# A Perceiver block with routed experts on one core: two-part second layer norm, expert weights indexed in SBUF, other places for the router steps

## The edit

The norm's moments and root of the 12 dense tiles are computed inside the pipeline's last steps, group 0 is normalised by VectorE there and turned by TensorE, and two hidden steps stand ahead of the router's first two. The router steps are placed by the work passed. W1 and W2 stay in SBUF and are indexed with the expert's number, which TensorE loads to a register; the row product is turned round (rows stationary, W1 moving), with two transposes and a VectorE copy behind the gelu. The unchanged x of the sorted tiles gets into the payload by one DMA, and the last 6 dense additions of 24 are taken in quarters between the sorted tiles.

```diff
@@ sync
+            sp.wait_ge(a_x2, NT)
+            sp.dma_start(PAY[:, :, P:2 * P], X[:, DENSE:NT, :]).then_inc(pay_ld, 16)
-            def load_weights(t):
-                expert = sp.value_load(OWN[0:1, t:t + 1], min_val=0, max_val=E - 1)
-                sp.dma_start(expert_w1(t), W1[bass.ds(expert, 1), :, :]...)
-                sp.dma_start(expert_w2(t)..., W2[bass.ds(expert, 1), :, :]...)
...
@@ scalar
+            pipeline(act, [(1, evac_xv), (5, evac_probs), (-1, centre), (3, exp_scores), (3, load_root), (5, evac_o), (4, early_root),
+                           (1, evac_last_values)], NT, 4, 6)
             evac_dense(0)
+            act.wait_ge(n2_std, 2)
+            nc.scalar.activation(std2[:, 4 * LATE:NT], std2[:, 4 * LATE:NT], ACT.Sqrt).then_inc(n2_rstd, 1)
@@ gpsimd
-            pool.wait_ge(r_inv, 1)
-            norm_dense(0)
             input_rest(0, 0)
+            pool.wait_ge(r_xn, 4)
             norm_dense(1)
             norm_dense(2)
+            pool.wait_ge(r_inv, 2)
             for t in range(DENSE, NT):
                 normalised(PAY[:, t - DENSE, 0:P], t).then_inc(r_pn, 1)
-                nc.gpsimd.tensor_copy(PAY[:, t - DENSE, P:2 * P], X[:, t, :]).then_inc(pay_x, 1)
@@ tensor
+            def early_turn(t, j):
+                if static(t) and t == NT - 1:
+                    turn_dense(0)
+            pipeline(pe, [(3, await_scores), (6, early_turn), (6, project_out), (3, scores), ...], NT, 4, 6)
...
-            def between():
-                passed[0] += 1
-                if passed[0] % 3 == 1 and passed[0] // 3 + 2 < steps:
-                    router_step(passed[0] // 3 + 2)
-                if passed[0] == 3 * steps - 2:
-                    router_step(steps)
+            due = [ROUND * (k - 1) for k in range(nb + 1)]       # ROUND = 2.4
+            due += [due[nb] + 2.0, due[nb] + 5.6, due[nb] + 10.5]
+            step_next = [2]
+            def between(work):      # 0.75 behind half a hidden step, 0.45 behind a quarter of expand
+                passed[0] += work
+                if step_next[0] <= steps and passed[0] >= due[step_next[0]]:
+                    router_step(step_next[0])
+                    step_next[0] += 1
+            hidden(0, 0, lambda w: None)
             router_step(0)
-            turn_dense(0)
+            hidden(0, 1, lambda w: None)
             router_step(1)
+            def load_experts(n):
+                if not own:
+                    pe.wait_ge(s_own, 1)
+                for t in range(len(own), min(len(own) + n, SLOTS)):
+                    own.append(pe.value_load(OWN[0:1, t:t + 1], min_val=0, max_val=E - 1))
             for u in range(LATE * E):
...
+                if u >= FIRST_LOAD:                              # 17
+                    load_experts(4)
                 expand(u // E, u % E, between)
...
+                last = mm(psum[t % 4][:, 0:F], XST[:, t % 3, :],
+                          w1_s[:, bass.ds(own[t], 1), :].rearrange("p a f -> p (a f)"))
+                last.then_inc(s_h, 1)
+            def turn_hidden(t):
+                pe.wait_ge(s_g, t + 1)
+                for j in range(FC):
+                    last = tr(psum[t % 4][:, F + j * P:F + (j + 1) * P], HST[:, t % 3, j * P:(j + 1) * P])
+                last.then_inc(s_turned, 1)
@@ vector
+            def early_moments(t, j):
+                if static(t) and t == NT - 1:
+                    dve.wait_ge(a_st, 4 * LATE)
+                    moments(n2_std, early, mv=mv2, std=std2)
+            def early_rows(t, j):
+                if static(t) and t == NT - 1:
+                    dve.wait_ge(n2_rstd, 1)
+                    V.reciprocal(rstd2[:, early], std2[:, early]).then_inc(r_inv, 1)
+                    dve.wait_ge(r_inv, 1)
+                    dve.wait_ge(a_tr, NT)
+                    for k in range(4):
+                        V.tensor_scalar(xn[:, 0, k, :], X[:, k, :], mv2[:, k:k + 1, 0], rstd2[:, k:k + 1],
+                                        ALU.subtract, ALU.mult).then_inc(r_xn, 1)
+            def evac_hidden(t):
+                dve.wait_ge(s_turned, t + 1)
+                wait_reuse(dve, s_y, t - 2)
+                V.tensor_copy(HTS[:, t % 3, :], psum[t % 4][:, F:2 * F]).then_inc(s_ht, 1)
+            for u in range(LATE * E - HELD):                     # HELD = 6
+                add_kept(u // E, u % E)
+            for t in range(SLOTS + 1):
+                if t < SLOTS:
+                    evac_hidden(t)
+                if t:
+                    add_rows(t - 1)
+                u = LATE * E - HELD + t // 4
+                if u < LATE * E:
+                    add_kept(u // E, u % E, [t % 4])
```

More of the change, by code:

```diff
@@ L221, in group_of @@
             return sum(t >= g for g in GROUPS[1:])
[L223 to L238, removed]
         TURNED = {2: 1, 7: 2}
-        def wave_of(t):
-            return sum(t >= w for w in WAVES[1:])
+        ROUND = 2.4
+        FIRST_LOAD = 17
+        HELD = 6
         XST = xn[:, 0, 0:3, :]
         HST = xg[:, :, :].rearrange("p a c -> p (a c)")[:, 0:3 * F].rearrange("p (t f) -> p t f", t=3)
+        HTS = QT[:, 0:3 * F].rearrange("p (t f) -> p t f", t=3)
         CNT, CUM, FULL = (QKR[:, k, :, :].rearrange("p a t -> p (a t)")[:, 0:E * SORTED]
@@ L440, in perceiver_block @@
         sent = sem("sent")
-        ld_w = [sem(f"ld_w{k}") for k in range(len(WAVES) - 1)]
+        pay_ld = sem("pay_ld")
+        s_turned = sem("s_turned")
+        s_ht = sem("s_ht")
         ld_row = [sem(f"ld_row{k}") for k in range(len(GROUPS) - 1)]
@@ L566, in _ @@
             sp.dma_start(w2_s[:, :, :, :], W2.rearrange("e (j f) c -> f e j c", f=P)).then_inc(ld_ffn, 16)
+            sp.wait_ge(a_x2, NT)
+            sp.dma_start(PAY[:, :, P:2 * P], X[:, DENSE:NT, :]).then_inc(pay_ld, 16)
             def store(g):
                 sp.dma_start(out_tiles[:, bass.ds(g * 4, 4), :], X[:, bass.ds(g * 4, 4), :]).then_inc(st_out, 16)
-            sp.wait_ge(s_own, 1)
-            def load_weights(t):
-                expert = sp.value_load(OWN[0:1, t:t + 1], min_val=0, max_val=E - 1)
[L577 to L586, removed]
             sp.wait_ge(sent, 16 * SORTED)
@@ L590, in _ @@
                 sp.dma_start(dst, rows_in[a * P:z * P, :].rearrange("(k p) c -> p k c", p=P)).then_inc(ld_row[k], 16)
-            for t in range(16, SLOTS):
-                load_weights(t)
             for g in range(LATE):
@@ L767, in evac_o, with load_root, early_root @@
                 nc.scalar.activation(SO[:, j, :], psum[7][:, 0:P], ACT.Copy).then_inc(a_so, 1)
[L769 to L779, removed]
+            def load_root(t, j):
+                if static(t) and t == NT - 1:
+                    nc.scalar.activation(warm[:, 1:2], warm[:, 1:2], ACT.Sqrt)
+            def early_root(t, j):
+                if static(t) and t == NT - 1:
+                    act.wait_ge(n2_std, 1)
+                    nc.scalar.activation(std2[:, 0:4 * LATE], std2[:, 0:4 * LATE], ACT.Sqrt).then_inc(n2_rstd, 1)
             def evac_dense(u):
@@ L785, in evac_dense @@
                 nc.scalar.activation(XH[:, u * 512:(u + 1) * 512], psum[4 + u % 2], ACT.Copy).then_inc(r_xh, 1)
+            act.wait_ge(n1_shift, 1)
+            centre(0, 0)
+            pipeline(act, [(1, evac_xv), (5, evac_probs), (-1, centre), (3, exp_scores), (3, load_root), (5, evac_o), (4, early_root),
+                           (1, evac_last_values)], NT, 4, 6)
             evac_dense(0)
+            act.wait_ge(n2_std, 2)
+            nc.scalar.activation(std2[:, 4 * LATE:NT], std2[:, 4 * LATE:NT], ACT.Sqrt).then_inc(n2_rstd, 1)
+            nc.scalar.activation(warm[:, 0:1], warm[:, 0:1], ACT.Exp)
+            act.wait_ge(t_act, 1)
+            nc.scalar.activation(PRB[:, :, :], PRB[:, :, :], ACT.Exp).then_inc(t_exp, 1)
             nc.scalar.activation(warm[:, 1:2], warm[:, 1:2], ACT.Gelu)
@@ L819, in gelu_rows @@
                 act.wait_ge(s_h, t + 1)
-                wait_reuse(act, s_y, t - 2)
+                wait_reuse(act, s_turned, t - 2)
                 nc.scalar.activation(HST[:, t % 3, :], psum[t % 4][:, 0:F], ACT.Gelu).then_inc(s_g, 1)
@@ L1010, in norm_dense @@
                     normalised(xn[:, u % 2, j, :], 4 * u + j).then_inc(r_xn, 1)
-            pool.wait_ge(r_inv, 1)
-            norm_dense(0)
             input_rest(0, 0)
+            pool.wait_ge(r_xn, 4)
             norm_dense(1)
             norm_dense(2)
+            pool.wait_ge(r_inv, 2)
             for t in range(DENSE, NT):
                 normalised(PAY[:, t - DENSE, 0:P], t).then_inc(r_pn, 1)
-                nc.gpsimd.tensor_copy(PAY[:, t - DENSE, P:2 * P], X[:, t, :]).then_inc(pay_x, 1)
+                if t == DENSE + 9:
+                    input_rest(1, 1)
             pool.wait_ge(ld_s, N_S)
             nc.gpsimd.tensor_copy(PAY[:, :, ROW - 1].bitcast(I32), token_s).then_inc(pay_x, 1)
-            input_rest(1, 1)
             input_rest(2, 0)
-            pool.wait_ge(pay_x, SORTED + 1)
```

(94 more changed lines are left out.)

## The program it belongs to

```python
x = x + _L0_xattn_ref(_layernorm(x), ctx_1024, ctx_1024, mask, Wq, bq, Wk, bk, Wv, bv, Wo, bo)  # 16 heads of 8
x = x + _L0_attn_ref(_layernorm(x), w_q, w_k, w_v, w_o)      # rotary, 32 positions, 4 key heads
x = x + _L0_ffn_ref(_layernorm(x), Wg, W1, W2)
# _L0_ffn_ref: T = 4096 tokens of 128, 8 experts of 128 -> 256 -> 128, float32
probs = softmax(xt @ Wg);  cap = T // E
_, top_idx = top_k(probs.T, cap)                 # each expert selects its 512 tokens
tok2exp = where(assigned, argmax(masked), argmax(probs))   # one expert for each token
for e in range(E):
    gate = where(tok2exp == e, weights, 0.0)
    out = out + gate[:, None] * (gelu(xt @ W1[e]) @ W2[e])
```

## Baseline

| | before |
|---|---|
| median of the runs | 782.64 us |
| the profiled execution's own time | 784.88 us |
| its span | 783.0 us |
| mean granted TensorE clock | 0.944 |
| busy share PE / DVE / ACT / POOL | 87% / 78% / 60% / 54% |
| PE busy, 640 to 660 us | 15.90 of 20 us at clock 0.73 |
| PE busy, 700 to 720 us | 20.00 of 20 us at clock 1.00 |
| PE busy, 760 to 783 us | 13.38 of 23 us at clock 0.80 |

### One profiled run, no edit

One profiled execution on the slowest core, in us unless ns is written; L12 is line 12 of the kernel. 1 busy time (PEld: TensorE's weight loads), 2 busy tenths in 40 slices (PEclk: granted clock), 3 DMA queues, 4 the chain that ended last, 5 costly groups with the idle time before them and its releaser, 6 DMA issues.

```text
span 783.0 us, 29155 instructions
## 1 busy us (share of the span) xinstructions
PE 678.1 (87%) x9915; PEld 533.0 (68%) x9915; DVE 611.3 (78%) x1435; ACT 469.9 (60%) x1499; POOL 421.2 (54%) x459
## 2 busy tenths in 40 slices
PE   4732999999999999999999975599999949999875
PEld 2422767777777777777777754477777738889764
DVE  6413989899999999999999966678888857779621
ACT  2732777777777777777777833445555444445542
POOL 4740464465455456455463318667777739407365
PEclk9975999999999999999999998789999958999988
DMA  7497434444444444444442003000000000007880
GB/s 167 103 162 180 90 80 87 90 85 96 89 89 96 86 88 96 85 96 88 82 83 62 1 3 107 2 3 4 3 0 0 5 1 1 1 1 227 273 266 25
DMA packets 195181, 60.81 MB, mean 78 GB/s; under 512 B 147556, under 2 KB 193512, under 8 KB 195122
## 3 DMA queue, kind: packets, MB, share of 16 engines
q1 hardware_dynamic: 192000, 55.65, 33.0%
q0 software_dynamic: 1824, 3.96, 1.4%
q10 hardware_dynamic: 1298, 0.40, 0.2%
HBM read 51.58 MB, written 8.83 MB: 77 GB/s over the span
## 4 chain that ended last, share of the span: by engine, by line
PE 48%; SPq 18%; DVE 10%; issue 9%; ACT 8%; POOL 3%; ACTq 1%; DMA 1%; DVEq 0%; POOLq 0%
PE bank L500 22%; PE energy L500 14%; PE bank L503 13%; SPq L531 9%; ACT PR L663 7%; DVE STAT L1545 2%; SPq L537 2%; DVE X L1813 2%; SPq L579 1%; SPq L554 1%; SPq L581 1%; POOL SX L954 1%; SPq L576 1%; POOL TQ L946 1%; DMA MK<-in_mask_BxSxS_ik 1%
## 5 line engine op out<-in xcount | busy, mean ns | idle before, releaser
L663 ACT ACTIVATE PR<-energy,STAT 128x256 f32<-128x256 f32 x512 | 234.4, 483 | 117.1 <-DVE STAT L1545 117.1
L1545 DVE TENSOR_REDUCE STAT<-energy 128x512 f32 (+1 forms) x256 | 164.1, 684 | 28.0 <-PE energy L500 27.8
L503 PE MATMUL bank<-ident,PR 128*128 128x128 f32 x1024 | 152.6, 283 | 30.5 <-DVE PT L1562 25.7
L1562 DVE COPY PT<-bank 128x512 f32<-128x512 f32 x256 | 161.6, 670 | 1.3 <-PE bank L503 1.3
L503 PEld LDWEIGHTS bank<-ident,PR 128*128 128x128 f32 x1024 | 110.0, 142 | 61.3 <-issue 49.7
L851 POOL TENSOR_TENSOR QB<-QT,headmask 128x512 f32<-128x512 f32 x32 | 33.3, 1040 | 193.0 <-DMA MK<-in_mask_BxSxS_ik 131.8
L663 ACT ACTIVATION_READ_ACCUMULATOR PR<-energy,STAT (+1 forms) x512 | 110.4, 216 | 0.0
L858 POOL TENSOR_SCALAR MZ<-MK 128x512 bf16<-128x512 int32 x64 | 94.1, 1487 | 5.9 <-DMA MK<-in_mask_BxSxS_ik 5.9
L500 PEld LDWEIGHTS bank<-wv_s,CT 128*128 128x128 f32 x512 | 67.8, 194 | 31.8 <-issue 31.7
L500 PE MATMUL bank<-PT,VT 128*32 128x128 f32 x2048 | 70.1, 278 | 0.1
L500 PE MATMUL bank<-wv_s,CT 128*128 128x128 f32 x512 | 68.4, 277 | 0.4 <-DVE OC L1554 0.4
(11 more groups left out here) (284 smaller groups left out, 1277.9 us busy)
## 6 DMA issues: line engine op xcount, KB each, us to landing
CX<-in_ctx SPq DMA_DIRECT2D x512, 32.0 KB, 2.6
MK<-in_mask_BxSxS_ik SPq DMA_DIRECT2D x128, 128.0 KB
rows_in<-fill SPq DMA_DIRECT2D x1, 3483.0 KB, 20.9
X<-in_x SPq DMA_DIRECT2D x4, 512.0 KB, 7.6
VLT<-v_last SPq DMA_DIRECT2D x4, 512.0 KB, 9.5
QT<-in_L_ffn_W SPq DMA_DIRECT2D x16, 128.0 KB, 3.5
OT<-in_L_ffn_W SPq DMA_DIRECT2D x16, 128.0 KB
PAY<-rows_in SPq DMA_DIRECT2D x2, 903.0 KB, 8.0
```

The lines of the kernel that those rows point to most:

```text
L503: return nc.tensor.transpose(o, i, ident[0:n, 0:n])
L663: nc.scalar.activation(PR[:, b, g, :], EB[:, g, e * KEYS:(e + 1) * KEYS], ACT.Exp, bias=STAT[:, bass.ds(t, 1), b, 1, g:g + 1].rearrange("p ...
L1545: V.tensor_reduce(STAT[:, bass.ds(t, 1), b:b + 2, 1, g:g + 1].rearrange("p a b g -> p (a b g)"), EB[:, g, :].rearrange("p (e k) -> p e k", ...
L1562: V.tensor_copy(PT[:, k % 2, e, 2 * half:2 * half + 2, :].rearrange("p g k -> p (g k)"), psum[1 if e else 7]).then_inc(ev_t, 1)
```

## Measured

The kernel needs nearly the same time, 0.44% less.

The changed kernel took 781.09 us (median of 20 runs, 777.49 to 785.41) against 784.26 us (20 runs, 781.42 to 786.71) for the kernel before on the same chips. The ratio is 0.9956 with a 95% interval of 0.9943 to 0.997: about 3.5 us faster, between 2.4 and 4.5.

What follows compares the result with a forecast made beforehand. The prediction took GpSimd's queue of 27 output scatters to bound the end. It summed 3 us there, 3.5 at the front, less 1.2 for the new stage: 5.3 us, 777.3; it predicted 777.5 us, range 772 to 783.

Steps and rivals of the forecast that it cites:

- The output scatters bound the end: End of the kernel: GpSimd's 27 output scatters set it; weights kept in SBUF give about 3 us there.
- The row loads no longer queue behind weight loads: Ahead of the sorted tiles: SyncE has no weight loads before the row loads, worth about 2 us.
- Dense work ends 5 to 6 us earlier: Drain and dense groups: two of 24 hidden steps in idle TensorE time; the rows then set the first sorted tile's start.
- The finer router places give 2.5 us: Router: finer places take perhaps 2.5 of the 10.2 us in VectorE's 15 waits, only what exceeds their floor.
- The drain gives 1 us back: Drain of self-attention: VectorE's added work loses 1 us.
- The new stage costs 1.2 us: Sorted rows: the new transpose stage between gelu and the second product costs 1.2 us at the front.
- The strongest way to the other side: Last dense steps: 27 expert-number loads at about 0.75 us put 20 us on TensorE, end near 788 us; slower: 0.14.

Runs made afterwards that it cites:

- the old sorted part: The changed kernel with its sorted-row part undone, early group, new places and payload DMA kept; 782.94 us, ratio 1.001 to the kernel before.

## Review

### Why the prediction was right in sign and too large in size

The forecast was 777.5 us from 782.64, 5.1 us faster, with a range of 772 to 783; 781.09 us lies in it. Measured side by side the change gives 3.5 us. (The early group, below, is dense group 0, which the change prepares in the drain, the last steps of self-attention's pipeline, with two hidden steps ahead of the router. A dense unit is one expert on one group: a hidden step, which is the product ahead of the gelu, and the product behind it.) The main cause of the measured outcome is the sorted-row stage: with its changes alone (expert weights indexed in SBUF, row product turned, the last six dense additions between the sorted tiles) the kernel ran at a ratio of 0.9956 to the one before, the same as the whole change; with everything but them it ran at 1.001 (0.9984 to 1.0035). In the profiles they close the hole among the output scatters (2.84 us) and take 2.47 us from the way between the last send and the row loads. No run separates the parts of this stage from each other.

- **The output scatters bound the end, and keeping the weights in SBUF gives about 3 us by closing the hole in their queue.** Right: 27 scatters took 33.75 us from first to last instead of 36.59, 2.84 us less, and 33.68 with the sorted part alone. TensorE's own stop for weights had been 5.8 us; the queue still had finished tiles to send then, and hid half of it. That the weights and not the dense additions moved between the tiles close the hole is read from this stop, which was a wait for the weights' DMA.
- **The row loads no longer queue behind weight loads on SyncE, about 2 us.** Right: from the last send to the issue it took 2.49 us instead of 4.96.
- **Dense work ends 5 to 6 us earlier, but the rows set the start of the sorted tiles.** Right in kind, too large in size: the two profiles put the dense end 4.8 us apart, but 2.3 of these lie ahead of the change, and counted from the last maxima of self-attention it ended 2.5 us earlier. Its start moved by 3.9 us; the rest went to the register loads (last item). TensorE then waited 2.75 us for rows. With the early group undone the dense work ended 3.3 us later, the first scatter came 5.46 us behind the first tile, and the whole took no longer. But the rows do not set the start by themselves: with the sorted-row changes alone the dense work was last by about 1.6 us, so an earlier dense end is worth that much there, and no more.
- **The finer router places give 2.5 us.** Wrong. With the old places put back into the changed kernel the way from the router's softmax to the first send was 60.33 us, with the new ones 60.60. This way did get shorter, from 63.47 us, and that was the early group's doing: at the new places it took 65.00 us without it and 60.60 with it. (At the old places it was 63.21 and 60.33, but there the payload's copy differs too.) The trace shows a part of how: its two hidden steps are done, and TensorE's clock is up, when the rounds start, and the first two rounds took 5.4 us instead of 6.7. The twelve rounds behind them took 34.3 us instead of 35.5, for which no run shows the reason. The forecast had read VectorE's waits above their floor as something that places alone could take away; these waits fell from 10.2 to 8.4 us, and with the old places put back they were 7.7.
- **The drain gives 1 us back.** Too small: from the last maxima to the router's softmax 17.07 us instead of 13.58, 3.5 us more, the same within 0.02 us in three other kernels with the early group (the old places, the 22 transposes, the old sorted part). Only VectorE's added work had been counted. The table load of 1.28 us ahead of a copy that TensorE waits for costs 1.0 us (moved by one step, the drain took 16.03). The rest is read from the timeline, and no run took it away: the early rows of group 0 delay the addition of a tile's attention output to x, and a small VectorE operation takes 1.26 us instead of 0.21 while GpSimd works. Drain, places and early group together were forecast at 1.5 us of gain up to the first send and lost 0.6 (77.05 to 77.67 us from the last maxima).
- **The new stage costs 1.2 us between the first tile and the first scatter.** This is the term that failed at the tail: 2.94 us. The stage itself costs 0.8 (5.32 against 4.52 us, with 22 transposes put ahead of the first sorted tile that kept the clock up), and 2.1 are TensorE at granted clock 0.50 for the first tiles, after it had sat idle for the rows. The part of the early dense end that lay beyond the rows thus made a gap that cost something. With the old router places the gap was 1.75 us, the clock stayed up and this stretch took 5.31 us.
- **The strongest way to the other side, expert numbers loaded on TensorE at 0.75 us each.** It came at a small price: from the start of the dense unit in which the loads begin to the end of the dense work it took 22.46 us, against 21.07 in the kernel before and in the one with the old sorted part. That is 1.4 us for 27 loads and not 20. The units in the middle, with four loads each, follow each other at 3.23 us instead of 3.17; the first with loads took 0.55 us more and the last stretch 0.6. Since TensorE then waited for rows, none of it was on the path. The 788 us named for this case were also added up too low: the dense end at 734.7 + 20 - 6, 5.7 to the first scatter, 33.4 of scatters and 5.1 behind the last give 793.

The terms close: from the last maxima to the end the change gave 2.47 + 2.84 us and lost 0.62 + 2.94 and 0.04, 1.7 us in all in the profiled executions. The timed difference is 3.5 us (2.4 to 4.5). Part of the distance may be executions of the changed kernel in which the clock does not fall, which would gain 3.8 us. The mean granted clock of all runs (0.9481 without and 0.9512 with the 22 transposes) speaks for most of them having the low clock, so the rest of the distance stays open. The other 2.3 us of the difference between the two spans lie ahead of every changed operation, where profiles differ by up to 5.9 us on their own, so one pair of spans must not be read as the gain.

On the clock, the Trainium skill ("TensorE: Matmul & The Clock Gate", "HAM oscillation — how this bites in real kernels") tells of kernels in which TensorE's waits for DMA bring its clock down again. This case's trace agrees: 1.00 ahead of the wait of 2.75 us, 0.50 behind it; the wait of 2.04 us in the kernel before left it at 1.00. On the slow small operations, the Trainium skill ("SBUF — State Buffer", "SBUF: two separate sides") says that a VectorE operation with two SBUF inputs and a GpSimd operation that reads SBUF exclude each other for the whole instruction. The trace agrees: in the changed kernel the subtraction of two SBUF operands that started at 637.26 ended with GpSimd's operation of 637.21 to 638.48.

### What to carry to other kernels

Where a serial queue at the end (here GpSimd's scatters, 1.29 us apart) paces the last stage, price every change by when that queue's first entry starts and by its holes; a stop of a faster engine ahead of it counts only in what is left over. Time won on an engine that then waits for something else is not neutral: the idle gap can lower TensorE's clock for the next tiles. Work put into a pipeline's drain stands in the engines' program order ahead of short chained steps, so count a table load and VectorE's waits on GpSimd there, not only the durations.

### What the runs showed of the hardware

- TensorE's granted clock fell to 0.50 behind waits for rows of 2.75, 3.01 and 5.72 us (three kernels of this study), and stayed at 1.00 behind waits of 2.04 and 1.75 us. It stood low for about 7 us in the changed kernel, while TensorE was busy nearly throughout from 734 on.
- 27 loads of a register from SBUF on TensorE, between products, lengthened the dense work by 1.4 us in all (22.46 against 21.07 us): 0.04 to 0.08 us for four of them in the middle units, 0.55 in the first unit with loads and 0.6 in the last stretch. On SyncE, the same load with its addresses took about 0.75 us ahead of each pair of DMAs.
- A VectorE subtraction on 128x20 elements took 1.26 us beside a GpSimd operation of 1.27 us, against 0.21 us on 128x32 with GpSimd idle; an earlier one on 128x12 took 1.03 us.
